# Experts' stage: the second layer's weights loaded in sixteen parts behind each third pair, where three whole loads were

### What is the reference?

```python
xn = layernorm(x)
x = x + L0_attn(xn) + L0_ffn(xn)      # L0_ffn: routed experts and shared ones
xn = layernorm(x)
x = x + L1_attn(xn, gamma, w_qkv, w_out) + L1_ffn(xn)

# in L0_ffn
s = softmax(u @ centroids.T + expert_biases)
topk_vals, topk_idx = top_k(s, 2)
xe = einsum('bsd,eod->bseo', u, Wr) + br          # 16 experts, 256 x 256 each
routed = einsum('bse,bseo->bso', g_topk, xe)

# in L1_attn
xn = rms_norm(x, gamma)                            # times (gamma + 1)
qkv = xn @ w_qkv
... softmax attention, 16 heads of 64 ...
return out @ w_out
```

### Which lines change?

The same 4 MB go to the same places in `w_raw`, in sixteen transfers of 256 KB, one behind each of the pairs 9, 12, 15, ... 54. A part of `w_qkv` is 128 rows of 512 numbers, so that each partition gets 2 KB in one piece where it got 12 KB. A part of `w_out` gives each partition two pieces of 1 KB. The waits of `settle` count the new number of transfers.

```diff
-        self.sources = [(slice(k * n, (k + 1) * n), io["w_qkv"][k * P:(k + 1) * P, :]) for k in range(KD)]
-        self.sources.append((slice(KD * n, KD * n + m), io["w_out"].rearrange("(q p) n -> p q n", p=P)))
...
-    def load(self, sp, i):
-        at, source = self.sources[i]
-        to = self.raw[:, at] if i < KD else self.raw[:, at].rearrange("p (q n) -> p q n", n=D)
-        sp.dma_start(to, source).then_inc(self.w_in[min(i, KD) // KD], 16)
+    def load(self, sp, io, i):
+
+        n = 3 * H * DH
+        if i < 12:
+            j, k = i // KD, i % KD
+            sp.dma_start(self.raw[:, k * n + j * S:k * n + (j + 1) * S], io["w_qkv"][k * P:(k + 1) * P, j * S:(j + 1) * S]).then_inc(self.w_in[0], 16)
+        else:
+            j = i - 12
+            at = slice(KD * n + j * S, KD * n + (j + 1) * S)
+            sp.dma_start(self.raw[:, at].rearrange("p (q n) -> p q n", n=D),
+                         io["w_out"].rearrange("(q p) n -> p q n", p=P)[:, 2 * j:2 * j + 2]).then_inc(self.w_in[1], 16)
...
-                if n in (16, 28, 40):
-                    second.load(sp, (n - 16) // 12)
+                if n % 3 == 0 and 0 <= n // 3 - 3 < 16:
+                    second.load(sp, io, n // 3 - 3)
...
-                    a.wait_ge(second.w_in[1], 16)
+                    a.wait_ge(second.w_in[1], 16 * 4)
...
-                    a.wait_ge(second.w_in[0], 16 * KD)
+                    a.wait_ge(second.w_in[0], 16 * 12)
```

### What does the profiler show before the change?

The page is one execution under the profiler, slowest core; times in us unless marked ns, Lnnn a source line. Parts: engine busy times, 40 slices in busy tenths (PEclk is TensorE's granted clock), DMA queues, the critical chain, the costliest instruction groups (busy, mean ns, idle before and its releaser), DMA issues.

```text
span 2929.3 us, 46455 instructions
## 1 busy us (share of the span) xinstructions
PE 2753.8 (94%) x13570; PEld 2044.7 (70%) x13570; DVE 2100.4 (72%) x3550; ACT 1855.5 (63%) x2684; POOL 1972.4 (67%) x1177
## 2 busy tenths in 40 slices
PE   5888789687999999999999999999999999999997
PEld 4555489575667777777777777777777777777775
DVE  6888566696677777777777777777777777777774
ACT  4555322242777777777777777777777777777774
POOL 4667610673677777777777777777777777777775
PEclk9999999898999999999999999999999999999999
DMA  4442488795122222222222222222222223222222
GB/s 131 139 148 97 134 265 259 248 304 185 45 62 50 65 59 56 63 54 68 44 72 47 65 53 67 49 67 59 54 69 51 65 45 74 45 66 53 67 50 49
DMA packets 250638, 266.71 MB, mean 91 GB/s; under 512 B 95984, under 2 KB 196592, under 8 KB 250096
## 3 DMA queue, kind: packets, MB, share of 16 engines
q1 hardware_dynamic: 238192, 231.47, 29.9%
q0 software_dynamic: 12288, 33.57, 3.6%
HBM read 123.37 MB, written 73.92 MB: 67 GB/s over the span
## 4 chain that ended last, share of the span: by engine, by line
PE 72%; ACT 1%; POOL 1%; DVE 1%; issue 1%; DMA 0%; SPq 0%; POOLq 0%; ACTq 0%; DVEq 0%
PE psV_b L1640 8%; PE psV_b L1635 8%; PE psV_b L1636 8%; PE psS_b L1623 8%; PE psS_b L1622 8%; PE psN_b L1608 8%; PE psY_b L1568 4%; PE psX_b L1568 4%; PE psY_b L1569 4%; PE psY_b L1570 4%; PE psX_b L1569 4%; PE psX_b L1570 4%; POOL pp_lo_b L1378 1%; PE psN_b L1690 1%; DVE vals_lo_b L1540 0%
## 5 line engine op out<-in xcount | busy, mean ns | idle before, releaser
L1378 POOL TENSOR_TENSOR pp_lo_b<-pf_b,pp_hi_b 128x1024 fp32r<-128x1024 f32 x512 | 1236.3, 2415 | 578.6 <-ACT pp_hi_b L1413 491.8
L1499 DVE TENSOR_REDUCE negmax_b<-psN_b 128x2 fp32r<-128x1024 f32 x512 | 626.8, 1224 | 331.8 <-PE psN_b L1608 324.1
L1408 ACT ACTIVATE pf_b<-psS_b 128x1024 f32<-128x1024 f32 x512 | 525.6, 1027 | 225.5 <-PE psS_b L1623 222.3
L1622 PE MATMUL psS_b<-qA_b,kA_b 128*128 128x512 f32 x1024 | 405.6, 396 | 6.5 <-DVE qB_b L1523 5.2
L1623 PE MATMUL psS_b<-qB_b,kB_b 68*128 68x512 f32 x1024 | 406.4, 397 | 0.0
L1636 PE MATMUL psV_b<-pp_hi_b,vals_lo_b 128*64 128x512 f32 x1024 | 403.2, 394 | 0.0
L1635 PE MATMUL psV_b<-pp_hi_b,vals_hi_b 128*65 128x512 f32 x1024 | 401.8, 392 | 1.5 <-DVE vals_lo_b L1540 0.2
L1429 ACT ACTIVATE kA_b<-psX_b 64x512 fp32r<-64x512 f32 x256 | 151.9, 593 | 286.8 <-PE psX_b L1570 283.6
L1640 PE MATMUL psV_b<-pp_lo_b,vals_hi_b 128*65 128x512 f32 x1024 | 320.5, 394 | 5.0 <-POOL pp_lo_b L1378 5.0
L1608 PE MATMUL psN_b<-kA_b,qA_b 128*128 128x512 f32 x1024 | 322.3, 396 | 1.8 <-DVE negmax_b L1499 1.5
L1413 ACT ACTIVATE pp_hi_b<-pf_b 128x1024 fp32r<-128x1024 f32 x256 | 271.6, 1061 | 8.1
(11 more groups left out here) (209 smaller groups left out, 5641.6 us busy)
## 6 DMA issues: line engine op xcount, KB each, us to landing
kA_b<-kA_b SPq DMA_DIRECT2D x128, 256.0 KB, 3.0
qB_b<-qA_b SPq DMA_DIRECT2D x128, 256.0 KB, 2.9
inverse_b<-inverse_dram SPq DMA_DIRECT2D x256, 128.0 KB, 3.0
xs_e<-rows_dram SPq DMA_DIRECT2D x144, 128.0 KB, 3.6
results_dram<-ys_e SPq DMA_DIRECT2D x72, 256.0 KB, 3.8
x_a<-x_dram SPq DMA_DIRECT2D x16, 512.0 KB, 4.7
part_dram<-x_s SPq DMA_DIRECT2D x32, 256.0 KB, 2.1
acc_s<-part_dram SPq DMA_DIRECT2D x32, 256.0 KB, 4.7
```

What stands on the lines that cost most here:

```text
L1378: pool.tensor_tensor(pp[1][:, c], pf[:, c], pp[0][:, c].bitcast(F32), ALU.subtract).then_inc(pl_pool, 1)
L1408: a.activation(pf[:, c], psS[:], ACT.Exp).then_inc(exp_act, 1)
L1499: v.tensor_reduce(negmax[:, n.slot(2), 2 * c:2 * c + 2], psN[:], AX.X, ALU.max, negate=True).then_inc(mx_dve, 1)
L1622: pe.matmul(psS[:, t], kA[:, s, keys], qA[:, s], start=True, stop=False)
```

### How long did it take before?

| what | value |
|---|---|
| time, median of 3 (lowest to highest) | 2928.01 us (2927.31 to 2934.45) |
| the profiled execution, and its span | 2931.08 us, 2929.3 us |
| PE busy | 2753.8 us (94%) |
| DVE, ACT, POOL busy | 2100.4, 1855.5, 1972.4 us |
| `xs_e<-rows_dram` | 144 issues of 128 KB, median 3.6 us to landing |
| `results_dram<-ys_e` | 72 issues of 256 KB, 3.8 us |
| `w_raw<-w_qkv_dram` | 2 issues of 1536 KB, 9.7 us |
| `w_raw<-w_out_dram` | 1 issue of 1024 KB, 8.6 us |

### Did it help?

New time over old: 0.9966, so close to no change.

| kernel | median | runs | ratio to before (95% interval) |
|---|---|---|---|
| before | 2932.64 us | 7 | 1 |
| after | 2921.74 us | 7 | 0.9966 (0.9954 to 0.9978) |

The kernel became faster by 0.34%, about 10 us. The medians differ by 10.9 us. The four runs of before that were made beside the changed kernel raised its median from 2928.01 us.

The account below looks back on a forecast made before the run. The experts' stage was taken as TensorE-bound except when tiles wait behind large loads. Minus 14.7 us of waits, minus about 2 for the clock, plus 5 for slower pace: about 12 us less, 2916 us, range 2909 to 2924.

Parts of the forecast that it names:

- The tiles queue behind 1.5 MB: In the experts' stage, TensorE's next tiles wait behind a large load of 1.5 MB, 4.8 us at 321 GB/s.
- Within the lead of five pairs: In the experts' stage, a 256 KB part holds the DMA engines 0.8 us, covered by loading tiles five pairs ahead.
- Minus 2 us for the clock: Granted clock falls to 0.69 to 0.86 around the experts' stage's stalls; removing them saves about 2 us.
- Plus 5 us for a slower pace: Experts' stage loses 5 us over 46 pairs, with DMA transfers near their limit and SyncE's issues tight.
- up to 8 us, of which the lead of five pairs absorbs some: In the experts' stage, SyncE's issue every third pair adds 0.17 us a pair, up to 8 us over 46 pairs.
- The way to the other side: Full queues hold SyncE about 2 us at each of sixteen loads: 32 us new waits, about 2943 us; slower 0.06.

### Why the prediction held, and which of its terms did not

**The main cause.** The change took away three blocks of 1.5, 1.5 and 1 MB that stood in front of TensorE's next tiles. In the kernel before, TensorE waited 14.7 us for tiles in the experts' stage, three times 4.4 to 4.9 us in one piece: a tile issued behind a block took up to 9.4 us to land, where 3.7 us is the median, and the tiles behind the first block were wanted 4.7 us after their issue. After the change no wait there is over 1.8 us. The stage shrank from 156.1 to 145.3 us, and the time fell by 0.34% (0.22 to 0.46%). With the same sixteen small loads put back at the three old places the waits returned (3.6, 3.0 and 2.4 us), the stage took 148.7 us and the gain was 0.11%, not clear of zero. There the tiles landed in at most 5.1 us, but six issues in a row held SyncE for 4.4 us before it could issue them. By length of stage, spreading is worth 3.4 us and cutting 7.4 us; by the whole kernel's ratio, spreading is worth more than half. The two disagree; the stage is from one trace each, and the intervals of the two ratios overlap. How the gain divides between cutting and spreading stays open.

**The forecast of the time held.** It said 12 us less, at 2916 us in a range of 2909 to 2924; measured were 2921.74 us, 10.9 us less by the medians and 10 by the ratio. All of the stage's gain reached the next stages, as forecast: the last stage's first matmul came 10.7 us earlier. That the sum came so close is in part luck: two of its terms were too small, and their errors cancelled, as shown below.

**"The tiles queue behind 1.5 MB": right, but not because of one queue.** With the three large loads issued by ScalarE the tiles still took up to 10.6 us to land, TensorE waited 13.6 us, and the kernel was no faster (ratio 0.9995, 0.9983 to 1.0007). So it is the DMA engines that are shared, not the queue. In that run a packet of 12 KB took a DMA engine 0.47 us at the median, in a tenth of cases over 0.9 us, and a packet of 1 KB of a tile about 0.05 us, by the trace's packet records. The Trainium skill's page "DMA: Bandwidth & Descriptors", section "Issuing engines are not separate DMA queues", says that transfers run on the same 16 engines whichever engine starts them; these rows agree.

**"Within the lead of five pairs": wrong as a size.** The forecast took it that a part, which holds the DMA engines for 0.8 us, is covered by the tiles' being loaded five pairs ahead. Five pairs would be 9 us. SyncE issues a pair's tiles only behind the wait for an earlier pair's results. SyncE and TensorE in the trace of the kernel before:

```profile
399.11 0.56 SPq L148 DMA_DIRECT2D w_raw<-w_qkv_dram  x1
399.85 1.46 SPq L802 DMA_DIRECT2D xs_e<-rows_dram  x2
```

```profile
400.70 0.51 PE L866 MATMUL psT_e<-ident_r,xs_e 128*128 128x128 f32 x4 [0.21 <-issue]
402.63 0.51 PE L866 MATMUL psT_e<-ident_r,xs_e 128*128 128x128 f32 x4
409.52 0.72 PE L866 MATMUL psT_e<-ident_r,xs_e 128*128 128x128 f32 x4 [4.89 <-DMA xs_e<-rows_dram]
412.72 0.67 PE L866 MATMUL psT_e<-ident_r,xs_e 128*128 128x128 f32 x4
415.45 0.45 PE L866 MATMUL psT_e<-ident_r,xs_e 128*128 128x128 f32 x4
417.24 0.45 PE L866 MATMUL psT_e<-ident_r,xs_e 128*128 128x128 f32 x4
```

The tiles issued at 399.85 us were wanted 1.9 us after 402.63, so the real lead was 4.7 us, and TensorE waited 4.9 us for them. A part's 0.8 us fits in 4.7 us too; a block of 1.5 MB does not. Tiles loaded nine pairs ahead, with the large loads kept, made all these waits for tiles vanish and the stage 9.1 us shorter (147.0 us; time ratio 0.9975, 0.9961 to 0.9988); what stayed were three waits for the stores' buffers. The length of the block and the shortness of the lead made the stall together.

**Minus 2 us for the clock: too small.** The forecast put the low granted clock around the stalls at 2 us. The rows above show more: behind the first stall the next groups of transposes are 3.20 and 2.73 us apart where 1.8 to 1.9 us is usual. Windows of the kernel before, in these two groups:

```profile
409.60:412.70 3.10, 3.10 (x16) 3.10 (x17) 0.69 (x1) 0.60 (x1) 0.00 (x0) 0.50 1.07 372
412.80:414.80 2.00, 2.00 (x12) 2.00 (x11) 1.45 (x3) 0.60 (x1) 0.00 (x0) 0.50 0.30 102
```

The granted clock is 0.50 (1.2 GHz) there, and TensorE has no gap. Over the three stalls, the two groups behind each add up to 5.9 us more than at 1.85 us each. In the changed kernel the granted clock is 1.00 from 371 us to the end of the stage.

**Plus 5 us for a slower pace: too small as well, and mostly for the second of its two reasons.** Saved were 14.7 us of waits for tiles and 5.9 us of slow pairs, 20.6 us in all; 10.8 us were kept, so about 10 us were given back. TensorE's waits for tiles and for its own issue in the changed kernel, 15 of them, sum to 9.8 us, of which 1.1 us of the second kind were there before. The two errors cancelled in the sum. The prediction named two reasons: the DMA engines, with 321 to 325 GB/s the most seen, and SyncE's issues. With the sixteen loads issued by ScalarE, so the same bytes, the stage took 138.6 us instead of 145.3 us and the engines moved 335 GB/s at a share of 1.00 while TensorE kept its pace. With sixteen issues on SyncE that brought a thirty-second of the bytes the stage was 143.8 us. So by these traces, one of each kernel, some 7 us of the price are SyncE's issues and about 1.5 us the bytes. The times of the whole kernels do not separate the three: their ratios to the kernel before, 0.9966 (0.9954 to 0.9978) for the change, 0.9957 (0.9941 to 0.9973) with the loads on ScalarE and 0.9975 (0.9963 to 0.9987) with almost no bytes, overlap.

SyncE's lateness is in the traces too. A store was issued 1.21 us after VectorE had finished its pair in the changed kernel and 0.46 us with the loads on ScalarE (means of pairs 9 to 59), while the stores landed no faster in the second (median 4.4 us against 4.1). A round of SyncE for one pair takes 1.52 us when nothing holds it, and a part of the weights every third pair makes it 1.72 us on average. Besides, in every one of these kernels some issues take over 1 us, whatever they bring. The kernel before has ten of them from 375 to 505 us, and this is one:

```profile
476.50 1.92 SPq L810 DMA_DIRECT2D results_dram<-ys_e  x1
```

The changed kernel has ten too, some 0.9 us too long each, which is another 0.14 us a pair. So SyncE needs 1.86 us a pair, an estimate from these rows, and TensorE about 1.89 us (14 pairs from 476.99 to 503.41 us of the kernel before): a delay is hardly ever made up. The forecast had this as "up to 8 us, of which the lead of five pairs absorbs some"; the 6.7 us that moving the loads gave back are most of it. Nine pairs of lead instead of five left the stage at 146.7 us, and VectorE then waited 28 times for stores that SyncE had issued late.

The same page of the Trainium skill, same section, calls the sequencer time saved by issuing on several engines "usually small relative to the DMA itself". The trace agrees on that ratio: a part took SyncE 0.47 us and landed in 4.8 us, both at the median. Yet the stage was 6.7 us of 145.3 us shorter without the sixteen issues on SyncE, because SyncE had no time to spare.

**The way to the other side did not happen.** It had SyncE held back 2 us at each of the sixteen loads, and the kernel at about 2943 us. The twelve parts of `w_qkv` took 0.47 us each at the median and 1.56 us at most.

### What carries over to other kernels?

A bulk load that has time should be cut into parts shorter than the lead of the transfers that are waited for, and spread. Take that lead from the trace, from a transfer's issue to its first use, and not from the number of buffers. Moving the large blocks to another issuing engine did not help (ratio 0.9995), because the DMA engines are shared. Moving the small parts shortened the stage from 145.3 to 138.6 us in one trace, which the kernel's time does not confirm: the engine that issues tiles and stores has a rate of its own, to be compared with the compute engine's time per round. More input buffers alone moved the wait to the output buffers.

### What was not expected?

With the small loads in three bursts, six issues of 256 KB in a row held SyncE for 4.38 us. The last two of them:

```profile
398.08 2.33 SPq L148 DMA_DIRECT2D w_raw<-w_qkv_dram  x2
```

Five of the six took 0.43 to 0.49 us, as single ones do, and the last 1.85 us. As issues of over 1 us occur in every one of the kernels, no run shows that the burst made this one. A tile behind the bursts landed in at most 5.1 us, while behind one issue of 1.5 MB, which took SyncE 0.57 us, it took 9.4 us. The delay moved from the DMA engines to the issuer, and TensorE's longest wait was shorter (3.6 against 4.9 us).

The last 15 us of the kernel run at a granted clock of 0.50 in some executions and at 0.77 or 0.82 in others. At 0.50 the last four output tiles are 3.4 us apart; in the others the first two are, and the rest 2.2 us. From the last stage's first matmul to the end it is 2219.7 to 2220.8 us in the four traces of the first kind, the changed kernel's among them, and 2214.8 to 2216.3 us in the four of the second, with that of the kernel before. Just ahead TensorE waited 9.5 to 10.3 us for one input in all eight, and 9.5 us in one of either kind, so this wait alone does not decide it. The 4 to 5 us are nearly half of what the change brought, and one profiled span against another would have shown 5.9 us where the stage gained 10.8 us.
